# Three clippings of quantised weights: from VectorE's queue to GpSimd's, in a two-layer gated cross-attention kernel

## The chip, the cores and the metric

One core of a Trainium2 chip runs the whole program. The metric is device microseconds of one execution, from the first to the last instruction and what lies around them. The engines are TensorE (PE; its weight loads are PEld), VectorE (DVE), ScalarE (ACT), GpSimd (POOL) and SyncE (SP); each takes its own queue of instructions in order, and semaphores tie the queues together.

## The reference

The input x is (8, 128, 128), a context of the same shape goes with it, and four gated residual steps follow one another:

```
x = x + tanh(g_xattn[0]) * xattn0(layernorm(x), ctx)   # 16 heads of 8, causal mask
x = x + tanh(g_ffn[0])   * ffn0(layernorm(x))          # bit-linear, inner 512
x = x + tanh(g_xattn[1]) * xattn1(layernorm(x), ctx)   # 8 strided keys a head
x = x + tanh(g_ffn[1])   * moe(layernorm(x))           # 16 experts, top 2, and a shared one

def _weight_quant(w):                                  # for w_gate, w_up, w_down of ffn0
    scale = 1.0 / clip(mean(abs(w)), 1e-5)
    return clip(round(w * scale), -1.0, 1.0) / scale
```

The change concerns the clip of `_weight_quant`, once for each of the three weights of ffn0 (each 128x512 numbers as they lie in SBUF).

## The kernel before

The order of each engine's work is written out by hand: a list of calls per engine, in which each call waits for semaphores and issues a few instructions. Batches are numbered n from 0 to 7, and the 16 heads are treated in two halves p of 0 and 1. The first 62 us are the first attention.

For a batch and a half, TensorE makes the scores twice, once by query (`score_masks`, `late_scores`, `early_scores`, L1258 to L1296) and once by key (`transposed_masks`, `early_keys`, `late_keys`, L1258 to L1313). VectorE takes the maxima over the first kind (`top`, two TENSOR_REDUCE at L816) and splits them into two bf16 parts (`split_max`: a CAST at L826, then a subtraction at L828). From batch 3 on (`SPLIT`), the maxima lie in `gmax`, in SBUF; ahead of that they lie in PSUM. TensorE transposes the split maxima (`max_rows`, L1325), ScalarE copies them out (`max_copy`, L505), TensorE subtracts them from the scores by key (`subtract_max`, L1339), ScalarE takes the exponential (`exp`, L512), and TensorE forms the heads (`heads`, L1360). VectorE divides by the sums (`heads_out`, a RECIPROCAL at L796 and a product at L798), TensorE projects (`y_proj`, L1252) and VectorE adds to x (`residual`, L802).

Between these, the weights of the feed-forward are quantised. For the weight m of 0 to 2, ScalarE scales and rounds it by adding a large constant (`weights_scaled`, L490, into `fq32`, semaphore `w_r32`), `weights_clipped` clips it to one step around that constant (L780, in place, semaphore `w_clipd`), and ScalarE subtracts the constant and writes bf16 (`weights_out`, L496, semaphore `w_q`). The weights are read by TensorE in `gate_up`, behind the attention.

ScalarE's list has at the place of interest:

```
            weights_out(0)
            exp(3, 0)
            exp(3, 1)
            max_copy(4, 0)
            weights_scaled(2)
            weights_out(1)
            weights_out(2)
            exp(4, 0)
```

TensorE's `transposed_masks(5, 0)` waits for `exp(4, 0)`, since it writes the bank that this exponential reads. TensorE's `max_rows(3, 1)` waits for `split_max(3, 1)`. GpSimd spreads values (`spread_values`, L319), masks queries (`queries_masked`, L329), adds a bias (`bias_into_x0`, L337), makes each norm's rstd (`rstd_of`, L300 and L303), and later normalises half of x (`late_normalize`, L356), prepares tokens for the second attention (`own_tokens`, L346) and clears a tile (L416).

Of the kernel before, what the change touches and what calls it, by code (L numbers as in the profile page):

```python
# [21 lines left out]
ALU = mybir.AluOpType  # L22
# [7 lines left out]
INNER = 512  # L30
# [11 lines left out]
MAGIC = 1.5 * 2.0 ** 23  # L42
# [13 lines left out]
def build(nc, x, ctxT, aw, fw, lw, sel, ew, out):  # L56
    es = ExitStack()
    with es:
        def sb(name, shape, dt=F32):
            return es.enter_context(nc.sbuf_tensor(name, shape, dt))  # L60

        def sem(name):
            return es.enter_context(nc.semaphore(name))
# [67 lines left out]
        fq32 = sb("fq32", [128, 3 * INNER])  # L131
# [55 lines left out]
        sm = {n: sem(n) for n in names}  # L187
# [6 lines left out]
        def side(t):  # L194

            return slice(HB * t, HB * t + HB)
# [98 lines left out]
        def _(pool):  # L295
            def rstd_of(r, s):

                hs = slice(s * HALF, (s + 1) * HALF)
                pool.wait_ge(sm[f"ln_mv{s}"], HALF * (r + 1))
                nc.gpsimd.tensor_scalar(ve[:, hs], mv[:, :].rearrange("p (b t) -> p b t", t=2)[:, hs, 1], EPS, None,  # L300
                                        ALU.add).then_inc(sm[f"ln_ve{s}"], 1)
                pool.wait_ge(sm[f"ln_ve{s}"], r + 1)
                nc.gpsimd.tensor_tensor(rstd[:, hs], ve[:, hs], mhalf[:, hs], ALU.pow).then_inc(sm[f"ln_rstd{s}"], 1)  # L303
# [8 lines left out]
            def spread_values(s, first, last, done):  # L312

                pool.wait_ge(sm["ld_a2"], 16)
                pool.wait_ge(sm["vz_late_zero" if s else "vz_zero"], 1)
                pool.wait_ge(sm["proj_out"], J_V[s] + 1)
                n = last - first
                for t in range(2):
                    nc.gpsimd.tensor_tensor(  # L319
                        vz[side(t), first:last, :, 16 + DK * t:16 + DK * (t + 1)],  # L320
                        vraw[side(t), first * D:last * D].rearrange("p (b k d) -> p b k d", b=n, d=DK),
                        a[side(t), A_BV:A_BV + D].rearrange("p (k d) -> p k d", d=DK).unsqueeze(1)
                        .to_broadcast([HB, n, 16, DK]), ALU.add).then_inc(sm["v_ok"], 1)
                    pool.wait_ge(sm["v_ok"], done + t + 1)
# [7 lines left out]
            def bias_into_x0(s):  # L332
# [4 lines left out]
                nc.gpsimd.tensor_tensor(xs, xs, gbo[:, :].unsqueeze(1).to_broadcast([128, HALF, D]),  # L337
                                        ALU.add).then_inc(sm["x_bo"], 1)

            def own_tokens(w, s):  # L340

                product, done = ((kb, "k3s"), (vb, "v3s"))[w]
                pool.wait_ge(sm["ld_l"], 16)
                pool.wait_ge(sm["proj_out"], J_RAW + w + 1)
                seen = raw3[:, w, :, s * HALF * KEYS:(s + 1) * HALF * KEYS].rearrange("p i t -> p t i")
                nc.gpsimd.tensor_tensor(product[:, s, :].rearrange("p (t c i) -> p t c i", c=HALF, i=HALF),  # L346
                                        seen.unsqueeze(2).to_broadcast([128, HALF * KEYS, HALF, HALF]),
                                        lws[:, L_SEES:L_SEES + H].rearrange("p (c i) -> p c i", c=HALF).unsqueeze(1)
                                        .to_broadcast([128, HALF * KEYS, HALF, HALF]),
                                        ALU.mult).then_inc(sm[done], 1)  # L350
# [55 lines left out]
            pool.wait_ge(sm['x_bo'], 2)  # L406
            pool.wait_ge(sm['qm_ok'], 2 * HG)
            spread_values(1, HALF, B, 4)
            rstd_of(1, 0)
            own_tokens(0, 0)  # L410
            own_tokens(0, 1)
            own_tokens(1, 0)
            rstd_of(1, 1)
            late_normalize()
# [315 lines left out]
        def _(dve):  # L730
            V = nc.vector
# [42 lines left out]
                                qT[:, s * W:(s + 1) * W].rearrange("p (b t) -> p b t", b=HALF),  # L774
                                a[:, A_MK + v:A_MK + v + 1], None, ALU.mult).then_inc(sm["qm_ok"], 1)

            def weights_clipped(m):

                dve.wait_ge(sm["w_r32"], m + 1)
                V.tensor_scalar(fq32[:, bass.ts(m, INNER)], fq32[:, bass.ts(m, INNER)], MAGIC + 1.0, MAGIC - 1.0,  # L780
                                ALU.min, ALU.max).then_inc(sm["w_clipd"], 1)

            def weight_scales():

                dve.wait_ge(sm["w_sum"], 1)
                V.tensor_scalar(fmean[:, :], bank[4][:, 0:3], 1.0 / (INNER * D), None, ALU.mult).then_inc(sm["w_mean"], 1)
                dve.wait_ge(sm["w_mean"], 1)
                V.tensor_scalar(fclip[:, :], fmean[:, :], QMIN, None, ALU.max).then_inc(sm["w_clip"], 1)
                dve.wait_ge(sm["w_clip"], 1)
                V.reciprocal(fscale[:, :], fclip[:, :]).then_inc(sm["w_scale"], 1)  # L790
                V.tensor_tensor(fdown[:, :], fclip[:, 2:3], tg[:, 2:3], ALU.mult).then_inc(sm["w_deq"], 1)

            def heads_out(n):

                dve.wait_ge(sm["a_PV"], 2 * n + 2)
                V.reciprocal(rl[:, :], bank[6 + n % 2][:, S:2 * S]).then_inc(sm["a_rl"], 1)  # L796
                dve.wait_ge(sm["a_rl"], n + 1)
                V.tensor_tensor(oT[:, :], bank[6 + n % 2][:, 0:S], rl[:, :], ALU.mult).then_inc(sm["a_on"], 1)  # L798
# [11 lines left out]
            def top(n, p):  # L810

                dve.wait_ge(sm["a_S"], 4 * n + 2 * p + 2)
                scored = banks[score_pair(n, p)][:, :].rearrange("p (g k) -> p g k", g=2)[:, :, 0:JW]\
                    .rearrange("p g (w c) -> p g w c", w=2)
                for u, keys in enumerate((slice(0, S), slice(S, PW))):
                    V.tensor_reduce(group_max(n, p)[:, u, :, :], scored[:, :, :, keys], AX.X,  # L816
                                    ALU.max).then_inc(sm["a_mx"], 1)

            def split_max(n, p):

                dve.wait_ge(sm["a_mx"], 4 * n + 2 * p + 2)
                if n:
                    dve.wait_ge(sm["a_mT"], 2 * n + p - 1)
                else:
                    dve.wait_ge(sm["const_ok"], 6)
                V.tensor_copy(split_of(p, 0), group_max(n, p)).then_inc(sm["a_hi"], 1)  # L826
                dve.wait_ge(sm["a_hi"], 2 * n + p + 1)
                V.tensor_tensor(split_of(p, 1), group_max(n, p), split_of(p, 0),  # L828
                                ALU.subtract).then_inc(sm["a_mid"], 1)
# [188 lines left out]
            residual(0)  # L1018
            top(3, 0)
            split_max(3, 0)  # L1020
            weights_clipped(0)
            top(3, 1)
            split_max(3, 1)
            heads_out(1)
            weights_clipped(1)
            top(4, 0)
            residual(1)
            split_max(4, 0)
            heads_out(2)
            top(4, 1)  # L1030
            weights_clipped(2)
            split_max(4, 1)
            dve.wait_ge(sm['a_y'], 3)
            heads_out(3)
# [864 lines left out]
```

## Time and profile before

| | |
|---|---|
| median of 3 runs | 167.19 us (167.15 to 167.4) |
| the profiled execution | 167.12 us |
| its span, first to last instruction | 165.4 us |
| TensorE busy | 153.3 us, 93% |
| VectorE busy | 122.9 us, 74% |
| ScalarE busy | 79.1 us, 48% |
| GpSimd busy | 42.1 us, 25% |

The shares are averages over the whole span. TensorE includes matmuls on a constant tile that only keep it at work (L1171, 18.8 us). The rows further down come from stretches, from single engines' queues and from the chain of work that ended last, which is followed back from the last instruction, at each step to what released it.

### The profile page before, as it was taken

What the parts mean: (1) busy time and instruction counts of PE and PEld (TensorE: products, weight loads), DVE (VectorE), ACT (ScalarE), POOL (GpSimd) and SP (SyncE); (2) the same over time, 40 slices, a digit from 0 to 9 for tenths busy, and PEclk for the clock granted to TensorE, in tenths of its full rate; (3) what the DMA queues carried; (4) which work ended last, traced back from release to release, by engine and by line L of the source; (5) the groups of instructions that cost most, each with busy time, mean ns of one, the idle gap of its engine ahead of it and who ended that gap; (6) DMA issues with size and microseconds to landing.
All of it is one profiled execution on the core that took longest, in us unless ns stands there. A gap on an engine that the chain in (4) does not pass through costs nothing.

```text
span 165.4 us, 5267 instructions
## 1 busy us (share of the span) xinstructions
PE 153.3 (93%) x2206; PEld 107.3 (65%) x2215; DVE 122.9 (74%) x354; ACT 79.1 (48%) x135; POOL 42.1 (25%) x62
## 2 busy tenths in 40 slices
PE   7978999999999999996798779999999999999993
PEld 5636768778788686675485555466784774565673
DVE  6589465899999888999679878759667583745562
ACT  1346698477443367984387735448203412302110
POOL 7833809900030003894510120330003000000000
PEclk9999999999999999999999999999999999999999
DMA  4989000000000000000000000000000000100001
GB/s 128 399 294 400 11 4 6 4 6 4 4 4 4 4 4 4 4 4 0 0 0 0 4 0 0 2 0 0 4 0 0 0 0 4 65 0 0 0 0 63
DMA packets 1895, 5.92 MB, mean 36 GB/s; under 512 B 208, under 2 KB 592, under 8 KB 1744
## 3 DMA queue, kind: packets, MB, share of 16 engines
q1 hardware_dynamic: 1152, 4.01, 6.6%
q10 hardware_dynamic: 720, 1.57, 2.6%
q8 instruction: 17, 0.28, 0.7%
q14 instruction: 6, 0.05, 0.1%
HBM read 5.06 MB, written 0.52 MB: 34 GB/s over the span
## 4 chain that ended last, share of the span: by engine, by line
PE 69%; DVE 17%; ACT 4%; issue 3%; POOL 2%; DMA 2%; another core or an unknown queue 0%; DVEq 0%; ACTq 0%
PE banks L1482 11%; PE banks L1504 11%; PE banks L1477 11%; PE banks L1360 7%; PE banks L1289 5%; PE banks L1258 4%; PE banks L1306 2%; DMA x_all<-in_x 2%; PE banks L1339 2%; DVE ffn_work L874 2%; DVE f_ah L877 2%; POOL rstd L303 2%; PE banks L1494 2%; PE banks L1325 2%; PE banks L1296 1%
## 5 line engine op out<-in xcount | busy, mean ns | idle before, releaser
L584 ACT ACTIVATE vz<-banks 128x512 f32<-128x512 f32 x20 | 11.8, 595 | 25.5 <-PE banks L1477 17.9
L1504 PEld LDWEIGHTS banks<-ews,vz 128*128 128x128 f32 x160 | 19.7, 192 | 4.5 <-issue 3.9
L991 DVE TENSOR_TENSOR vz<-vz,banks 128x512 f32<-128x512 f32 x20 | 13.7, 685 | 11.4 <-PE banks L1494 3.3
L1482 PE MATMUL banks<-nT,ews 128*128 128x512 f32 x40 | 20.5, 597 | 0.2
L1477 PE MATMUL banks<-nT,ews 128*128 128x512 f32 x40 | 20.2, 595 | 0.1
L1504 PE MATMUL banks<-ews,vz 128*128 128x128 f32 x160 | 20.1, 275 | 0.0
L1171 PE MATMUL banks<-idle 128*128 128x256 bf16 x131 | 18.8, 293 | 1.3 <-DVE idle L994 1.2
L982 DVE TENSOR_TENSOR vz<-vz,banks 128x512 f32<-128x512 f32 x20 | 13.5, 681 | 7.3 <-PE banks L1482 5.8
L1171 PEld LDWEIGHTS banks<-idle 128*128 128x128 bf16 x131 | 13.5, 105 | 5.3 <-DVE idle L994 1.2
L512 ACT ACTIVATE pT<-banks 128x768 f32<-128x768 f32 x16 | 12.6, 810 | 7.4 <-PE banks L1339 6.9
L300 POOL TENSOR_SCALAR ve<-mv 128x4 f32<-128x4 f32 x8 | 2.0, 248 | 54.6 <-DVE mv L737 54.5
L816 DVE TENSOR_REDUCE gmax<-banks 128x4 f32<-128x512 f32 (+1 forms) x20 | 10.2, 551 | 1.2 <-PE banks L1296 1.1
L1289 PE MATMUL banks<-km,qT 32*64 32x256 f32 x128 | 10.0, 400 | 0.4 <-ACT qT L437 0.4
L1477 PEld LDWEIGHTS banks<-nT,ews 128*128 128x128 f32 x40 | 6.7, 190 | 5.3 <-issue 4.7
L1482 PEld LDWEIGHTS banks<-nT,ews 128*128 128x128 f32 x40 | 7.2, 190 | 4.6 <-issue 3.3
L796 DVE RECIPROCAL rl<-banks 128x128 f32<-128x128 f32 x8 | 7.6, 955 | 2.5 <-PE banks L1360 1.2
L1306 PE MATMUL banks<-qm,kT 32*64 32x256 f32 x128 | 9.3, 400 | 0.0
L505 ACT ACTIVATE mT<-banks 64x128 bf16<-64x128 f32 x16 | 4.3, 271 | 10.3 <-PE banks L1325 10.0
L816 DVE TENSOR_REDUCE banks<-banks 128x4 f32<-128x512 f32 (+1 forms) x12 | 6.2, 560 | 4.1 <-PE banks L1296 4.0
L1360 PE MATMUL banks<-pT,vz 128*32 128x128 f32 (+1 forms) x256 | 8.6, 250 | 0.0
L303 POOL TENSOR_TENSOR rstd<-ve,mhalf 128x4 f32<-128x4 f32 x8 | 8.4, 1051 | 0.7
L1360 PE MATMUL banks<-pT,ob 128*32 128x128 f32 (+1 forms) x256 | 8.3, 246 | 0.0
(178 smaller groups left out, 314.5 us busy)
## 6 DMA issues: line engine op xcount, KB each, us to landing
ews<-in_ew SPq DMA_DIRECT2D x1, 1928.5 KB, 8.5
fws<-in_fw SPq DMA_DIRECT2D x1, 768.0 KB, 8.0
cT<-in_ctxT ACTq DMA_DIRECT2D x2, 256.0 KB, 5.5
x_all<-in_x SPq DMA_DIRECT2D x2, 256.0 KB, 4.7
lws<-in_lw ACTq DMA_DIRECT2D x1, 449.0 KB, 8.5
sels<-in_sel ACTq DMA_DIRECT2D x1, 320.0 KB, 8.8
a<-in_aw ACTq DMA_DIRECT2D x1, 256.0 KB, 5.1
out_x<-x_all SPq DMA_DIRECT2D x1, 256.0 KB, 2.0
```

The source lines that it names most:

```text
L512: nc.scalar.activation(pT[:, 2 * p:2 * p + 2, :], banks[p][:, :].rearrange("p (g k) -> p g k", g=2)[:, :, 0:JW], ACT.Exp, scale=SCALE).the ...
L584: nc.scalar.activation(e_sil[:, k % 2, :], bank[hidden_bank(2 * k)][:, :], ACT.Silu)\
L816: V.tensor_reduce(group_max(n, p)[:, u, :, :], scored[:, :, :, keys], AX.X, ALU.max).then_inc(sm["a_mx"], 1)
L982: V.tensor_tensor(e_t[:, u, :], e_sil[:, u, :], bank[hidden_bank(2 * k + 1)][:, :], ALU.mult).then_inc(sm["e_tr"], 1)
L991: V.tensor_tensor(e_h[:, u, :], e_t[:, u, :], spread_bank(spread_of(k))[:, :], ALU.mult).then_inc(sm["e_hr"], 1)
L1171: mm(bank[t][:, 0:2 * S], idle[:, 0:128], idle[:, :], start=True, stop=True)
L1289: mm(by_pair(score_bank(n, j)[side(t), 0:JW])[:, :, 0:S], qT[strip(j), n * S + HB:(n + 1) * S], km[strip(j), n, t:HG:2, :], start=False, s ...
L1306: mm(by_pair(bank[j][side(t), 0:JW])[:, :, 0:S], kT[strip(j), n * S:n * S + HB], qm[strip(j), n, t:HG:2, :], start=False, stop=False, skip ...
L1360: last = mm(bank[6 + n % 2][strip(g), out0 + u * HB:out0 + S], held, probs, start=(values and p == 0 and u == 0), stop=(p == 1), skip_grou ...
L1477: mm(bank[hidden_bank(2 * k)][:, :], expert(k % NC)[0], nT4[:, s, :], start=True, stop=True).then_inc(sm["e_gp"], 1)
L1482: mm(bank[hidden_bank(2 * k + 1)][:, :], expert(k % NC)[1], nT4[:, k // NC, :], start=True, stop=True).then_inc(sm["e_up"], 1)
L1504: last = mm(bank[t][:, b * D:(b + 1) * D], e_h[:, u, b * S:(b + 1) * S], expert(c)[2], start=(c == 0 and (b == 0 or s == 1 and b == 2)), s ...
```

## The change

`weights_clipped` is taken out of VectorE's list, where its three calls stood among the batches 3 and 4, and written for GpSimd with the same operation, operands and semaphores. All three calls stand one behind the other in GpSimd's list, behind the second `spread_values` and ahead of the rstd of the second norm.

```
@@ gpsimd
+            def weights_clipped(m):
+
+                pool.wait_ge(sm["w_r32"], m + 1)
+                nc.gpsimd.tensor_scalar(fq32[:, bass.ts(m, INNER)], fq32[:, bass.ts(m, INNER)], MAGIC + 1.0, MAGIC - 1.0,
+                                ALU.min, ALU.max).then_inc(sm["w_clipd"], 1)
...
             spread_values(1, HALF, B, 4)
+            weights_clipped(0)
+            weights_clipped(1)
+            weights_clipped(2)
             rstd_of(1, 0)
@@ vector
-            def weights_clipped(m):
-
-                dve.wait_ge(sm["w_r32"], m + 1)
-                V.tensor_scalar(fq32[:, bass.ts(m, INNER)], fq32[:, bass.ts(m, INNER)], MAGIC + 1.0, MAGIC - 1.0,
-                                ALU.min, ALU.max).then_inc(sm["w_clipd"], 1)
...
             split_max(3, 0)
-            weights_clipped(0)
             top(3, 1)
             split_max(3, 1)
             heads_out(1)
-            weights_clipped(1)
             top(4, 0)
             residual(1)
             split_max(4, 0)
             heads_out(2)
             top(4, 1)
-            weights_clipped(2)
             split_max(4, 1)
```

GpSimd's queue before, from the masked queries to the rstd of the second norm (`fq` in these rows and in the trace's is the tile `fq32`, the number being left out, `full` and `rest` are `full` and `rest1`):

```order
L329 TENSOR_SCALAR qm<-qT,a 128x4x128 x4
L319 TENSOR_TENSOR vz<-rest,a 64x64x8 x2
L300 TENSOR_SCALAR ve<-mv 128x4
L303 TENSOR_TENSOR rstd<-ve,mhalf 128x4
L346 TENSOR_TENSOR kb<-full,lws 128x512 x2
```

The same place of GpSimd's queue in the changed kernel:

```order
L329 TENSOR_SCALAR qm<-qT,a 128x4x128 x4
L319 TENSOR_TENSOR vz<-rest,a 64x64x8 x2
L343 TENSOR_SCALAR fq<-fq 128x512 x3
L300 TENSOR_SCALAR ve<-mv 128x4
L303 TENSOR_TENSOR rstd<-ve,mhalf 128x4
L352 TENSOR_TENSOR kb<-full,lws 128x512 x2
```

The three clippings (L343) stand together between the spread values and the rstd; each still waits for its own `w_r32`.

VectorE's queue before, from the maxima of batch 3, first half, to the split of batch 4, first half:

```order
L816 TENSOR_REDUCE gmax<-banks 128x4 x2
L826 CAST mxs<-gmax 128x2x2x2
L828 TENSOR_TENSOR mxs<-gmax,mxs 128x2x2x2
L780 TENSOR_SCALAR fq<-fq 128x512
L816 TENSOR_REDUCE gmax<-banks 128x4 x2
L826 CAST mxs<-gmax 128x2x2x2
L828 TENSOR_TENSOR mxs<-gmax,mxs 128x2x2x2
L796 RECIPROCAL rl<-banks 128x128
L798 TENSOR_TENSOR oT<-banks,rl 128x128
L780 TENSOR_SCALAR fq<-fq 128x512
L816 TENSOR_REDUCE gmax<-banks 128x4 x2
L802 SCALAR_TENSOR_TENSOR x_all<-banks,tg,x_all 128x128
```

The same place of VectorE's queue in the changed kernel (its lines are numbered three higher):

```order
L819 TENSOR_REDUCE gmax<-banks 128x4 x2
L829 CAST mxs<-gmax 128x2x2x2
L831 TENSOR_TENSOR mxs<-gmax,mxs 128x2x2x2
L819 TENSOR_REDUCE gmax<-banks 128x4 x2
L829 CAST mxs<-gmax 128x2x2x2
L831 TENSOR_TENSOR mxs<-gmax,mxs 128x2x2x2
L799 RECIPROCAL rl<-banks 128x128
L801 TENSOR_TENSOR oT<-banks,rl 128x128
L819 TENSOR_REDUCE gmax<-banks 128x4 x2
L805 SCALAR_TENSOR_TENSOR x_all<-banks,tg,x_all 128x128
```

Both clippings are gone from between the maxima; the third is taken likewise from between the maxima and the split of batch 4, second half. TensorE's and ScalarE's queues are the same as before.

## Rows read from the trace of the kernel before

**Rows 1.** The page: busy us, share of the span and instructions of each engine.

```profile
PE 153.3 (93%) x2206; PEld 107.3 (65%) x2215; DVE 122.9 (74%) x354; ACT 79.1 (48%) x135; POOL 42.1 (25%) x62
```

**Rows 2.** Stretches: length, busy of PE, PEld, DVE, ACT, POOL, granted clock, DMA.

```profile
28.00:44.00 16.00, 15.91 (x527) 12.21 (x527) 14.53 (x38) 9.84 (x18) 5.25 (x4) 1.00 0.03 6
44.00:62.00 18.00, 17.72 (x621) 14.09 (x623) 16.18 (x53) 7.71 (x15) 1.27 (x2) 1.00 0.02 4
```

**Rows 3.** The chain that ended last, 28 to 62 us: start, us, what.

```profile
33.18 0.22 PE banks L1296 x8
...
35.48 0.26 PE banks L1325 x8
35.74 0.23 PE banks L1258 x4
...
43.11 0.82 ACT pT L512
...
43.98 0.41 PE banks L1258 x8
```

**Rows 4.** VectorE in order of time: start, us, line, operation, count, [idle before].

```profile
31.87 0.45 DVE L826 CAST mxs<-gmax 128x8 bf16<-128x8 f32 x1
...
32.49 1.26 DVE L780 TENSOR_SCALAR fq<-fq 128x512 f32<-128x512 f32 x1
33.68 1.01 DVE L816 TENSOR_REDUCE gmax<-banks 128x4 f32<-128x512 f32 x2
34.72 0.17 DVE L826 CAST mxs<-gmax 128x8 bf16<-128x8 f32 x1
34.92 0.17 DVE L828 TENSOR_TENSOR mxs<-gmax,mxs 128x8 bf16<-128x8 f32 x1
...
36.20 0.42 DVE L780 TENSOR_SCALAR fq<-fq 128x512 f32<-128x512 f32 x1
...
39.56 1.01 DVE L816 TENSOR_REDUCE gmax<-banks 128x4 f32<-128x512 f32 x2
40.78 0.43 DVE L780 TENSOR_SCALAR fq<-fq 128x512 f32<-128x512 f32 x1 [0.21 <-ACT fq L490]
```

**Rows 5.** ScalarE in order of time, around the weights.

```profile
31.65 0.81 ACT L490 ACTIVATE fq<-fws,magic,fscale 128x512 f32<-128x512 f32 x1
...
33.88 0.81 ACT L490 ACTIVATE fq<-fws,magic,fscale 128x512 f32<-128x512 f32 x1
...
39.95 0.80 ACT L490 ACTIVATE fq<-fws,magic,fscale 128x512 f32<-128x512 f32 x1
40.66 1.32 ACT L496 ACTIVATE fq<-fq,magic 128x512 bf16<-128x512 f32 x2
```

**Rows 6.** GpSimd in order of time, around 31 to 48 us and 74 to 76.

```profile
31.20 2.27 POOL L319 TENSOR_TENSOR vz<-rest,a 64x512 f32<-64x512 f32 x2
47.70 0.23 POOL L300 TENSOR_SCALAR ve<-mv 128x4 f32<-128x4 f32 x1 [14.22 <-DVE mv L737]
...
74.01 1.52 POOL L346 TENSOR_TENSOR vb<-full,lws 128x512 f32<-128x512 f32 x1
75.47 0.95 POOL L416 MEMSET wT<- 128x1024 bf16 x1
```

**Rows 7.** GpSimd's groups: busy us, mean ns of one, idle before.

```profile
L329 POOL TENSOR_SCALAR qm<-qT,a 128x512 f32<-128x512 f32 x4 | 6.2, 1568 | 4.7 <-ACT qT L437 4.7
L356 POOL TENSOR_SCALAR ffn_work<-x_all,mv,rstd 128x128 f32<-128x128 f32 x4 | 3.1, 799 | 0.1
...
L300 POOL TENSOR_SCALAR ve<-mv 128x4 f32<-128x4 f32 x8 | 2.0, 248 | 54.6 <-DVE mv L737 54.5
```

**Rows 8.** VectorE in order of time, one row at 74.87 us.

```profile
74.87 1.57 DVE L847 TENSOR_SCALAR f_a<-f_a 128x4 f32<-128x4 f32 x1
```

**Rows 9.** GpSimd's rstd and the VectorE instruction that waited for it.

```profile
79.43 1.04 POOL L303 TENSOR_TENSOR rstd<-ve,mhalf 128x4 f32<-128x4 f32 x1
...
80.58 1.11 DVE L745 TENSOR_SCALAR full<-x_all,mv,rstd 128x128 f32<-128x128 f32 x4 [1.56 <-POOL rstd L303]
```

## The prediction

> **What bounds the kernel now.** I read the page first: the row of busy shares has TensorE at 93% and VectorE at 74% [rows 1]. An average over a kernel of several stages says little about one place, so the next view is the table by stretches for the time in which the three clippings lie. From 28 to 44 us TensorE is busy 15.91 of 16.00 us, at a granted clock of 1.00, and VectorE 14.53 us [rows 2]. TensorE is the bound there; VectorE runs close behind it and feeds it. The reader is to see how little room is left: all that a relief of VectorE could give back in these 16 us is TensorE's idle time, 0.09 us (0.28 us in the 18 us behind).
>
> Third, the chain of work that ended last. Around 35 us it runs from matmul to matmul without a hole; at 43.11 it leaves TensorE for one ScalarE instruction, an exponential of 0.82 us, and returns at 43.98 [rows 3]. Those are the two places at which this change can touch the end. At 35.48 TensorE multiplies the row maxima (`max_rows`, four matmuls for each half of the heads, so the second half begins at about 35.6); it needs the split that VectorE finishes with the CAST at 34.72 and the subtraction of 0.17 us at 34.92, ending at 35.09 [rows 4]. That is half a microsecond of slack. At 43.98 TensorE needs the exponential, and ScalarE's queue holds the last `weights_out` right ahead of it [rows 5]. There the slack is nothing, and 1.1 us for `weights_out` itself (its pair ended at 40.66 + 1.32 = 41.98, the exponential began at 43.11).
>
> **The change, part by part.** *Removed:* three VectorE instructions of 1.26, 0.42 and 0.43 us [rows 4], 2.1 us. They lie under TensorE's matmuls, so they are worth at most TensorE's 0.09 us of idle time [rows 2]; I put 0. The first was 0.8 us longer than its sisters, to which I come back.
>
> *Added:* three GpSimd instructions, in a stretch where that engine stood idle for 14.2 us, behind the spreading of the values (31.20 + 2.27 = 33.47) and ahead of the row at 47.70 [rows 6]. Queued behind them is the rstd of the next norm, whose input comes at 47.7 anyway; so nothing on GpSimd is late.
>
> *Their length, D,* is on no row. Two rows are near [rows 7]. `queries_masked` is as large (128x512, f32) but has one operation: 1.57 us. `late_normalize` has two operations, as the clipping has, on a quarter of the elements: 0.80 us. With the 0.25 us that 4 elements take as the fixed part, that is 4.4 ns an element, and 2.5 us for 512. Each row is like the clipping in one respect and unlike it in another, so I take the middle, 2.0 us, and keep 1.57 and 2.5 as the ends.
>
> Of this length the Trainium skill would say less: "GPSIMD Engine Reference", section 3.1 (elementwise cycle accounting), has 512 elements measured at 769 ns in its best loop. By that D would be 0.8 us and the sum 0 (rival 3); the row of `queries_masked`, a one-input instruction of that size, has twice as much.
>
> *The first wait.* Two rows show VectorE held up while GpSimd works. The CAST at 31.87 took 0.45 us in place of 0.17, and the clipping behind it 1.26 us in place of 0.42, ending at 33.75, while GpSimd ran from 31.20 to 33.47 [rows 4, 6]. Far later a VectorE instruction on 4 elements (L847) took 1.57 us, from 74.87 to 76.44, while GpSimd ran one instruction from 74.01 to 75.53 and the next, with no wait between them, from 75.47 to 76.42 [rows 6, 8]. It came free 0.02 us behind the second one: not at the border of the two. So a short VectorE instruction that reads and writes SBUF waits for GpSimd, and a GpSimd instruction queued directly behind another leaves it no gap.
>
> Now the changed order. The first clipping's input is ready (ScalarE's step at 31.65), so it runs from 33.47 to 35.47. The second's input is ready at 33.88 + 0.81 = 34.69 [rows 5], before the first has ended, so it follows without a gap, to 37.47. VectorE, freed of its clipping, starts the maxima of the second half once their scores are there (33.40 [rows 3]) and wants to issue the CAST about 1.04 us later, between 34.5 and 34.7: in the first clipping. Held as at 74.87, it ends at about 37.5, and the subtraction ends 0.2 us later, at 37.7. TensorE waited for that at 35.6: **2.1 us lost** (D = 1.57: 36.84, 1.2 us; D = 2.5: 38.7, 3.1 us). TensorE takes its queue in order, so all behind it moves along.
>
> Why those VectorE instructions were held stands in the Trainium skill, "SBUF — State Buffer", section "Who interferes with whom": one port pair belongs to GpSimd and to VectorE's two-port modes, as an exclusive lock. The same section says that who issues first has it, by which the CAST would go ahead of the second clipping; the row at 74.87 went the other way. What it would give is the first rival.
>
> *The second wait.* Relative to TensorE the third clipping keeps its place: its input ends at 39.95 + 0.80 = 40.75, it starts at 40.8 and ends at 42.8. An engine that waits for GpSimd starts 0.11 us after its end (80.47 to 80.58 [rows 9]), so `weights_out(2)` runs from 42.9 for 0.7 us, and the exponential that was due at 43.11 starts at 43.6: **0.5 us lost** (D = 1.57: 0.1; D = 2.5: 1.0). TensorE has no other work in its queue at that place, as the chain shows.
>
> *Sum:* 0 + 2.1 + 0.5 = 2.6 us, with ends of 1.3 and 4.1. Nothing later gives it back: from 44 to 62 us TensorE is busy 17.72 of 18.00 us, and the feed-forward's chain starts from its last heads. The profiled execution took 167.12 us (span 165.4), the median is 167.19, so 0.07 lies between them. That makes **169.8 us** (168.4 to 171.3 by D).
>
> **Rivals.**
> 1. *The CAST slips in between the two clippings.* For it: at 32.32 a CAST did end at the border of two GpSimd instructions [rows 4, 6]; against it, the second of those waits for the first to be done, which leaves a gap, and the clippings have no such wait on one another. The CAST is then through at 35.5 and the subtraction at 35.7: 0.1 us, plus 0.5: 167.8 us (D = 1.57: 167.3; D = 2.5: 168.8).
> 2. *The CAST isn't held at all* (it writes only 8 elements a row), and the ScalarE wait alone remains: 0.5 us, 167.7. Against it is the 0.45 us at 31.87.
> 3. *Not slower: the clippings are short.* If D is under 1.2 us the first ends at 34.67, the CAST goes, and the second can't start before 34.7; under 1.5 us `weights_out(2)` ends in time for 43.11 as well. That is 167.2 us. Against it is 1.57 us for one operation; for it, that minimum and maximum against constants need no scalar read from SBUF.
> 4. *The relief shows:* 0.1 us at most by TensorE's idle time, and 0.4 if the stretch to 62 us is counted: 166.8.
> 5. *The third clipping holds a CAST too.* The CAST of the next batch wants to go at 39.56 + 1.04 = 40.6 and the third clipping starts at 40.8, so 0.2 us decides. Lost, it costs up to D in place of the 0.5: 171.3, or more with a long D.
>
> By the Trainium skill ("SBUF — State Buffer", the same section) a VectorE instruction with two SBUF inputs also waits for a GpSimd instruction that reads SBUF. In the first rival the subtraction, which has two, would then wait for the second clipping after all, and the time would be the forecast's; no row before shows that for so long a GpSimd instruction.
>
> **How the numbers follow.** Forecast 0.52; rival 1: 0.22 (of which 0.06, with a short D, can't be told from no change); rival 2: 0.06 (0.01); rival 3: 0.13; rival 4: 0.04, rival 5: 0.03. A measurement of this kernel tells about 0.2%, 0.33 us, from no change. Faster by more: 0.04. Within: 0.13 + 0.06 + 0.01 = 0.20. Slower: 0.76. The range reaches from rival 1 with a short clipping to the forecast's upper end and a little of rival 5: 167.3 to 171.6; left out are rivals 3 and 4 and the far end of 5, 0.20. The forecast's own range is 168.4 to 171.3.
>
> **What would show it.** The three GpSimd rows: D between 1.6 and 2.5 us, the second directly behind the first. VectorE's CAST behind the maxima of batch 3, second half: some 3 us long, ending with the second clipping (rival 1: with the first; rivals 2 and 3: 0.17 us). TensorE then has a wait of about 2 us before its `max_rows`, named after VectorE's subtraction, where it had none. ScalarE's third L496 row (L505 in the new file) starts late and the exponential behind it directly follows. From 62 us on the two traces are the same, moved by the sum. I am wrong if D is under 1.2 us, if the port comes free at the border of two instructions, or if TensorE's granted clock, 1.00 throughout, falls after the stall, which none of these rows prices.

## The result, and the profile after

The kernel with the change took 168.06 us (median of 20 runs, 167.58 to 169.67); the kernel before, run beside it, 167.26 (20 runs, 166.72 to 169.34). The ratio is 1.005, with a 95% interval of 1.0034 to 1.0065: slower by 0.8 us, between 0.6 and 1.1. The forecast was 2.6 us. (Here and below the ratios and their intervals leave out runs in a slower state of the chip; the medians and ranges do not.) The profiled execution took 167.92 us with a span of 165.9 (before: 167.12 and 165.4), so 0.5 of its 0.8 us lie in the span; the other 0.3 lie around it, where no row stands.

First the busy row of the page after, which answers to [rows 1], and the two stretches of [rows 2] (length, busy of PE, PEld, DVE, ACT, POOL, granted clock, DMA).

```profile
PE 153.7 (93%) x2206; PEld 107.3 (65%) x2215; DVE 121.1 (73%) x351; ACT 79.3 (48%) x135; POOL 43.9 (26%) x65
```

```profile
28.00:44.00 16.00, 15.91 (x527) 12.20 (x530) 12.73 (x35) 9.97 (x18) 7.10 (x7) 1.00 0.02 6
44.00:62.00 18.00, 17.72 (x622) 14.08 (x624) 16.17 (x53) 7.70 (x15) 1.26 (x2) 1.00 0.01 4
```

In the stretch of the clippings VectorE is relieved of 1.8 us (14.53 to 12.73), GpSimd has 1.85 more, and TensorE's busy time is 15.91 us, as it was. Up to 62 us the change neither cost nor gave anything. GpSimd's timeline after (start, us, line, operation, count, idle before) says why:

```profile
31.18 2.28 POOL L319 TENSOR_TENSOR vz<-rest,a 64x512 f32<-64x512 f32 x2
33.55 0.62 POOL L343 TENSOR_SCALAR fq<-fq 128x512 f32<-128x512 f32 x1
34.77 0.62 POOL L343 TENSOR_SCALAR fq<-fq 128x512 f32<-128x512 f32 x1 [0.60 <-ACT fq L499]
40.82 0.63 POOL L343 TENSOR_SCALAR fq<-fq 128x512 f32<-128x512 f32 x1 [5.43 <-ACT fq L499]
```

A clipping takes 0.62 us. The first ends at 34.17, the second waits until 34.77 for ScalarE, and so there is no unbroken run. VectorE, the rows that answer to [rows 4]:

```profile
33.47 1.02 DVE L819 TENSOR_REDUCE gmax<-banks 128x4 f32<-128x512 f32 x2 [0.97 <-PE banks L1296]
34.53 0.17 DVE L829 CAST mxs<-gmax 128x8 bf16<-128x8 f32 x1
34.73 0.17 DVE L831 TENSOR_TENSOR mxs<-gmax,mxs 128x8 bf16<-128x8 f32 x1
...
40.59 0.17 DVE L829 CAST mxs<-gmax 128x8 bf16<-128x8 f32 x1
```

The CAST lies in the gap between two clippings and takes its 0.17 us, 0.2 us earlier than before; the one of 40.59 is through 0.06 us before the third clipping. ScalarE (answering to [rows 5]) and the chain (to [rows 3]):

```profile
40.64 1.56 ACT L505 ACTIVATE fq<-fq,magic 128x512 bf16<-128x512 f32 x2
43.09 0.81 ACT L521 ACTIVATE pT<-banks 128x768 f32<-128x768 f32 x1 [0.89 <-PE banks L1339]
```

```profile
35.47 0.25 PE banks L1325 x8
...
43.09 0.82 ACT pT L521
...
43.96 0.41 PE banks L1258 x8
```

The last `weights_out` ends at 42.20 in place of 41.98 and the exponential still begins at 43.09, 0.02 us ahead of its old time. The chain is that of before.

So the loss arises behind the attention, at places that the diff doesn't touch. Here are GpSimd's products from layer 1 on, before and then after:

```profile
64.52 3.01 POOL L346 TENSOR_TENSOR kb<-full,lws 128x512 f32<-128x512 f32 x2 [15.48 <-ACT full L453]
67.94 1.53 POOL L346 TENSOR_TENSOR vb<-full,lws 128x512 f32<-128x512 f32 x1 [0.40 <-ACT full L453]
```

```profile
64.50 3.01 POOL L352 TENSOR_TENSOR kb<-full,lws 128x512 f32<-128x512 f32 x2 [15.56 <-ACT full L462]
68.25 1.53 POOL L352 TENSOR_TENSOR vb<-full,lws 128x512 f32<-128x512 f32 x1 [0.74 <-ACT full L462]
```

The first product (`kb`) starts at the same time; the second (`vb`) starts 0.31 us later. It is put down to ScalarE, but that copy ended at 67.79 before and at 67.78 after. The chain of after shows the hole behind it (start, us, what):

```profile
67.41 0.37 ACT full L462
67.78 0.03 issue
67.81 0.02 POOLq L350
67.83 0.43 issue
68.25 1.53 POOL vb L352
...
71.22 3.15 POOL ffn_work L362 x4
```

GpSimd's sequencer has handled the wait at 67.83 and then for 0.43 us waits for nothing that the profile shows (before: 0.09). All that follows is on the chain, through the four `late_normalize` rows to VectorE, and it arrives 0.3 us late there: the reduction at 74.46, before at 74.15. A second such hole stands on VectorE. The rows of after, and then the one of before:

```profile
74.46 0.69 DVE L847 TENSOR_REDUCE f_a<-ffn_work 128x4 f32<-128x512 f32 x1 [0.36 <-POOL ffn_work L362]
...
108.21 1.12 DVE L754 TENSOR_SCALAR full<-x_all,mv,rstd 128x128 f32<-128x128 f32 x4 [0.51 <-POOL rstd L303]
```

```profile
74.15 0.69 DVE L844 TENSOR_REDUCE f_a<-ffn_work 128x4 f32<-128x512 f32 x1
...
107.54 1.12 DVE L745 TENSOR_SCALAR full<-x_all,mv,rstd 128x128 f32<-128x128 f32 x4 [0.15 <-POOL rstd L303]
```

From 0.31 us the lag has grown to 0.67. The rstd that this instruction waits for (1.04 us) began at 106.71, before at 106.40, so VectorE follows it after 0.46 us in place of 0.11.

### The profile page after: what moved, and what is told of

Its sections match the earlier page's. It is cut to its first block, busy times and chain, and to the rows that moved or that the text cites. A ratio compares the mean times of both kernels' runs of the same rounds, so it can differ in the third digit from the quotient of the medians.

```text
span 165.9 us, 5267 instructions
## 1 busy us (share of the span) xinstructions
PE 153.7 (93%) x2206; PEld 107.3 (65%) x2215; DVE 121.1 (73%) x351; ACT 79.3 (48%) x135; POOL 43.9 (26%) x65
## 3 DMA queue, kind: packets, MB, share of 16 engines
q10 hardware_dynamic: 720, 1.57, 2.7%
## 4 chain that ended last, share of the span: by engine, by line
PE 69%; DVE 11%; POOL 9%; ACT 4%; issue 4%; another core or an unknown queue 0%; DVEq 0%; POOLq 0%; ACTq 0%
PE banks L1482 11%; PE banks L1504 11%; PE banks L1477 11%; PE banks L1360 7%; PE banks L1289 5%; PE banks L1258 4%; POOL rstd L303 3%; PE banks L1306 2%; PE banks L1339 2%; POOL ffn_work L362 2%; PE banks L1494 2%; PE banks L1325 2%; POOL vz L388 2%; PE banks L1296 1%; PE banks L1192 1%
```

## The experiments

**The theory (R).** The sequencer of an engine, the part that hands it its instructions, stops for some 0.35 us at one fixed place of its list, whatever instruction stands there. On GpSimd that is ahead of the 47th instruction in the changed kernel's trace (behind the 68th record, when the sequencer's own are counted), on VectorE ahead of the 270th (behind the 319th record). Where the engine is still busy with an earlier instruction, the stop is hidden; directly behind a wait that ends last it is paid. The change makes GpSimd's list three longer ahead of that place and VectorE's three shorter, so that another instruction comes to stand there: on GpSimd the `vb` product (44th before, 47th now), on VectorE the normalising (273rd before, 270th now). The rival is that the delays come from the clippings themselves: from where they run, or from what they leave the ports and queues.

Three kernels move the lists alone. `pad` is a tile that nothing reads.

**a1**: the changed kernel with one tiny GpSimd instruction far ahead, so that the `vb` product becomes the 48th.

```
+            for c in range(1):
+                nc.gpsimd.memset(pad[:, c:c + 1], 0.0)
             rstd_of(0, 1)
```

> The changed kernel with one more tiny GpSimd instruction (a clear of a spare column, in GpSimd's idle time at 8 to 10 us). Theory R (a pause of some 0.35 us stands at a fixed place in each engine's list, whatever instruction comes there; the change moved GpSimd's list by three, so that the pause falls right behind the wait at 67.8 us): one instruction more moves the pause ahead of that wait, under the running product; the first vb product starts at about 67.9 instead of 68.25, the max behind the late normalising at 74.15 instead of 74.46, and the span is 0.3 us shorter than the changed kernel's 165.9: 165.6; time about 167.75, ratio to before 1.003. Rival C (the clippings on GpSimd themselves cost it, by the port or by their wait): vb still at 68.25, span 165.9, 168.06 us, ratio 1.005.

**a2**: the changed kernel with one tiny VectorE instruction ahead of its clear of `vz`, so that the normalising becomes the 271st.

```
+            for c in range(1):
+                V.memset(pad[:, 4 + c:5 + c], 0.0)
```

> The changed kernel with one more tiny VectorE instruction ahead of its first long clear. Theory R: VectorE's list became three shorter, so its pause falls on the first normalising instruction behind the wait for the rstd at 107.75 us (start 108.21, 0.46 behind the rstd, 0.10 before the change); one instruction more puts it under the product ahead of that wait: 0.10 again, and the span 0.2 us shorter than 165.9: 165.7; time about 167.85. Rival C: the 0.46 stays, 165.9 and 168.06.

**a3**: both.

> The changed kernel with both extra instructions. Theory R: both pauses are covered again, span 165.4 or 165.3 (before: 165.4), time within 0.2% of the kernel before, 167.3. Rival C: 165.9 and 168.06, ratio 1.005.

GpSimd's `vb` product and VectorE's normalising, in a1, a2 and a3:

```profile
67.93 1.53 POOL L353 TENSOR_TENSOR vb<-full,lws 128x512 f32<-128x512 f32 x1 [0.41 <-ACT full L465]
107.91 1.12 DVE L757 TENSOR_SCALAR full<-x_all,mv,rstd 128x128 f32<-128x128 f32 x4 [0.51 <-POOL rstd L304]
```

```profile
67.99 1.55 POOL L353 TENSOR_TENSOR vb<-full,lws 128x512 f32<-128x512 f32 x1 [0.73 <-ACT full L463]
107.59 1.11 DVE L755 TENSOR_SCALAR full<-x_all,mv,rstd 128x128 f32<-128x128 f32 x4 [0.16 <-POOL rstd L304]
```

```profile
67.82 1.52 POOL L353 TENSOR_TENSOR vb<-full,lws 128x512 f32<-128x512 f32 x1 [0.40 <-ACT full L465]
107.42 1.11 DVE L757 TENSOR_SCALAR full<-x_all,mv,rstd 128x128 f32<-128x128 f32 x4 [0.15 <-POOL rstd L304]
```

The idle times in brackets are what to read. One more instruction on GpSimd takes the hole from GpSimd alone (0.74 to 0.41, VectorE still 0.51); one more on VectorE takes it from VectorE alone (0.51 to 0.16, GpSimd still 0.73); with both, both are gone and the clippings still on GpSimd. The clippings' place is not the cause of the holes. How much each hole costs at the end can be read from the spans, but the start of the `kb` product differs by up to 0.29 us between these executions for reasons of the first 60 us, so I take the span from there on (subtracted before rounding):

| kernel | span, us | `kb` starts | the rest | hole on GpSimd | hole on VectorE |
|---|---|---|---|---|---|
| before | 165.36 | 64.52 | 100.84 | no | no |
| after | 165.86 | 64.50 | 101.36 | yes | yes |
| a1 | 165.55 | 64.52 | 101.03 | no | yes |
| a2 | 165.40 | 64.24 | 101.16 | yes | no |
| a3 | 165.24 | 64.41 | 100.82 | no | no |
| b2 | 165.45 | 64.28 | 101.17 | yes | no |

By pairs that differ in one hole, the one on GpSimd costs 0.32 to 0.35 us at the end (b2 and a2 against before and a3, after against a1) and the one on VectorE 0.19 to 0.21 (a1 against before and a3, after against a2). The second isn't on the chain that ended last, but it reaches TensorE: a1's matmuls lie 0.11 us behind those of a3 up to 109.1 us and 0.32 us from L1421 on, which reads the normalised `full`. The timed ratios to the kernel before are 1.0012 (0.9983 to 1.0042), 1.0023 (0.9991 to 1.0055) and 1.0017 (0.9986 to 1.0047), 12 runs of each (medians 167.51, 167.74 and 167.29 us, before 167.34). All three hold 1, where that of the changed kernel didn't, but they overlap its interval too, and they can't tell one of the three from another. For that the rows above must do.

One part of the loss does go with the clippings. The time of a run less its span has a median of 1.9 to 2.0 us in every kernel with the clippings on GpSimd (after, a1, a2, a3, and d1 below), with or without holes, and of 1.7 to 1.8 in every one with them on VectorE (before, and b1 and d2 below). So some 0.2 us around the span came with the move and isn't brought back by the extra instructions; what makes it isn't shown.

**b1 and b2**: the same from the other side. The kernel before, clippings on VectorE, with three tiny GpSimd instructions ahead of `rstd_of(0, 1)`: the `vb` product becomes the 47th, as in the changed kernel.

```
+            for c in range(3):
+                nc.gpsimd.memset(pad[:, c:c + 1], 0.0)
             rstd_of(0, 1)
```

> The kernel before, clippings on VectorE, with three tiny GpSimd instructions more in its idle time at 8 to 10 us. Theory R: GpSimd's pause falls right behind the wait at 67.8 us, as in the changed kernel: vb product at about 68.25, span 0.3 us longer than 165.4: 165.7; time about 167.6, ratio 1.002, without any clipping moved. Rival C: no change, 165.4 and 167.26.

It measured 1.0036 (1.0004 to 1.0068, median 167.8 us of 12 runs). The execution that was profiled, one of the twelve, took 813.59 us (span 811.9), of no use for tenths of a microsecond; over the other eleven the median span is 165.9 us, that of the kernel before beside it 165.6. So the same kernel was profiled again:

> The kernel of b1_before_pool3 once more, for a trace in an undisturbed execution. Theory R: GpSimd's first vb product starts about 0.45 us after ScalarE's copy ends (0.15 in the kernel before), the maximum behind the late normalising 0.3 us later than 74.15, span about 165.7. Rival C: 0.15, 74.15, 165.4.

```profile
68.05 1.52 POOL L347 TENSOR_TENSOR vb<-full,lws 128x512 f32<-128x512 f32 x1 [0.75 <-ACT full L456]
...
107.63 1.12 DVE L748 TENSOR_SCALAR full<-x_all,mv,rstd 128x128 f32<-128x128 f32 x4 [0.16 <-POOL rstd L304]
```

The hole is there, 0.75 us of idle time in place of 0.40, though no clipping has moved; VectorE's, whose list is the old one, is not. The `kb` product of this execution began at 64.28, so the absolute times that were expected are 0.2 us off, and the span was expected 0.3 us longer than it came out; the rest behind `kb`, in the table, is 0.33 longer than that of before.

**c1**: what the length of a clipping depends on, and whether an unbroken run would have held the CAST (theory H, the prediction's first wait). Four more clippings between the first and the second (into `kb` and `vb`, unused then), and six other GpSimd instructions at 49 us, into tiles unused then; the kernel still computes the same. A theory S said that the slow GpSimd instructions of [rows 7] are slow for their scalars, which are read from SBUF.

```
             weights_clipped(0)
+            src = fws[:, 0:512]
+            for dst in (kb[:, 0, :], kb[:, 1, :], vb[:, 0, :], vb[:, 1, :]):
+                nc.gpsimd.tensor_scalar(dst, src, MAGIC + 1.0, MAGIC - 1.0, ALU.min, ALU.max)
             weights_clipped(1)
             weights_clipped(2)
             rstd_of(1, 0)
+            k0, k1 = a[:, A_MK:A_MK + 1], a[:, A_MK + 1:A_MK + 2]
+            nc.gpsimd.tensor_scalar(n4[:, 0, :], src, 3.0, None, ALU.mult)
+            nc.gpsimd.tensor_scalar(n4[:, 1, :], src, k0, None, ALU.mult)
+            nc.gpsimd.tensor_scalar(nT4[:, 0, :], src, k0, k1, ALU.subtract, ALU.mult)
+            nc.gpsimd.tensor_scalar(nT4[:, 1, :], src, 3.0, 2.0, ALU.subtract, ALU.mult)
+            nc.gpsimd.tensor_scalar(kq[:, 0, :], src, MAGIC + 1.0, MAGIC - 1.0, ALU.min, ALU.max)
...
```

> The changed kernel with four more clippings of the same size (into tiles that are free then) between the first and the second, with no wait among them, so that GpSimd works without a gap from 33.55 to about 37.3 us over the CAST that VectorE wants to issue at 34.53; and six single instructions in GpSimd's idle time behind 49 us that differ in one respect each. Theory H (the prediction's step: a short VectorE instruction on SBUF is held to the end of an unbroken run of GpSimd): the CAST ends at about 37.2, TensorE waits some 1.7 us ahead of its max_rows, and all later stages of the attention move by that. Rival B (it slips in at the border of two instructions): the CAST ends by about 35.0 and TensorE waits for nothing. On the lengths: theory S (a scalar that is read from SBUF makes the instruction slow) expects 0.62 us at 512 elements for every form with constants, one operation or two, and 1.5 us or more with one or two scalars from SBUF; the rival that minimum and maximum are quick operations expects the form with constants but subtract and multiply to be as slow as the others.

GpSimd and then VectorE in c1:

```profile
33.83 0.61 POOL L343 TENSOR_SCALAR fq<-fq 128x512 f32<-128x512 f32 x1
34.53 1.32 POOL L418 TENSOR_SCALAR kb<-fws 128x512 f32<-128x512 f32 x2
35.92 1.29 POOL L418 TENSOR_SCALAR vb<-fws 128x512 f32<-128x512 f32 x2
37.27 0.61 POOL L343 TENSOR_SCALAR fq<-fq 128x512 f32<-128x512 f32 x1
...
49.20 1.50 POOL L423 TENSOR_SCALAR n<-fws 128x512 f32<-128x512 f32 x1
50.69 1.57 POOL L424 TENSOR_SCALAR n<-fws,a 128x512 f32<-128x512 f32 x1
52.24 2.08 POOL L425 TENSOR_SCALAR nT<-fws,a 128x512 f32<-128x512 f32 x1
54.30 1.95 POOL L426 TENSOR_SCALAR nT<-fws 128x512 f32<-128x512 f32 x1
56.32 0.61 POOL L427 TENSOR_SCALAR kq<-fws 128x512 f32<-128x512 f32 x1
```

```profile
34.81 0.36 DVE L839 CAST mxs<-gmax 128x8 bf16<-128x8 f32 x1
35.21 0.17 DVE L841 TENSOR_TENSOR mxs<-gmax,mxs 128x8 bf16<-128x8 f32 x1
...
50.31 0.42 DVE L839 CAST mxs<-gmax 128x8 bf16<-128x8 f32 x1
50.77 0.63 DVE L841 TENSOR_TENSOR mxs<-gmax,mxs 128x8 bf16<-128x8 f32 x1
...
52.51 0.52 DVE L839 CAST mxs<-gmax 128x8 bf16<-128x8 f32 x1
...
56.50 0.46 DVE L839 CAST mxs<-gmax 128x8 bf16<-128x8 f32 x1
```

S falls: a multiplication takes 1.50 us with a constant and 1.57 with a scalar from SBUF, two operations 1.95 and 2.08. What is short is minimum and maximum against constants: 0.61, a third of the other two-operation form on the same elements. H falls too: GpSimd works on until 37.88 with no gap over 0.1 us, but the CAST, issued at 34.81, came free at 35.17, at the border of the first two extra instructions (the first ended at 35.15, the second began at 35.21). TensorE's longest wait for the subtraction was 0.2 us, and the run cost nothing: c1 was 0.28 us behind the changed kernel ahead of it, at 29 us, and still is at VectorE's maxima of 37.14 (36.86 there).

The long instructions behind 49 us did cost something. They held VectorE up for 0.2 to 0.5 us at a time, never to the end of GpSimd's work at 57.84: the CASTs of 50.31 and 56.50 came free at a border (50.73 and 56.96, GpSimd's at 50.71 and 56.93), two instructions inside one, as far as GpSimd's spans are exact: at 51.40 in that of 50.69 to 52.26, at 53.03 in that of 52.24 to 54.32. TensorE waited 0.8 us for VectorE's maxima there, in two places where the changed kernel has no such wait, and `kb` began at 65.62 in place of 64.50. The one run took 168.6 us (span 166.7), with 11 us more work for GpSimd. It bears R out as well: with the longer GpSimd list its hole is gone from the `vb` product (0.41, the 57th), and VectorE's, at the 270th, stays (0.51).

**d1 and d2**: does the relief of VectorE bring anything when the holes are out of the way? On the chain of both kernels stands the 1.57 us of [rows 8], held by the last GpSimd instructions of [rows 6]. d2 is the kernel before with the second of these, the clear of `wT`, moved to directly behind the second `spread_values`, where GpSimd is idle; d1 is the changed kernel with the clear directly behind the third clipping, and a2's pad. (GpSimd's list ahead of the `vb` product is one longer by it, as in a1.)

```
             spread_values(1, HALF, B, 4)
+            nc.gpsimd.memset(wT[:, :], 0.0).then_inc(sm['wT_zero'], 1)
...
             own_tokens(1, 1)
-            nc.gpsimd.memset(wT[:, :], 0.0).then_inc(sm['wT_zero'], 1)
```

> The changed kernel with GpSimd's clear of wT moved from behind the last vb product (75.78) to directly behind the third clipping, where GpSimd stands idle, and one tiny VectorE instruction more at its start. Theory R: the moved clear also moves GpSimd's pause ahead of the wait at 67.8, so 0.3 us come back, and the VectorE instruction brings back 0.2. Beside it VectorE's instruction on 4 elements at 75.2, which waits for vb and for the clear (1.57 us), now waits for vb alone: some 0.6 us, up to 0.95 less on the chain. Span about 164.5 to 164.9, time about 166.4 to 166.8, faster than both. If that instruction isn't on the chain by so much, 165.4 and 167.3.

> The kernel before, clippings on VectorE, with the clear of wT moved to directly behind the second spread_values: what the clear's move is worth without the change. Expected 0.5 to 0.95 us shorter than before: span 164.5 to 164.9, as d1_wT_early_dve1, since the clippings themselves cost and bring nothing; if moving the clippings brings something of its own, d1 is faster than this one.

The row of d1, and that of d2:

```profile
74.87 0.69 DVE L851 TENSOR_SCALAR f_a<-f_a 128x4 f32<-128x4 f32 x1
```

```profile
74.62 0.69 DVE L847 TENSOR_SCALAR f_a<-f_a 128x4 f32<-128x4 f32 x1
```

Both have 0.69 us in place of 1.57, and the spans are 164.5 and 164.2 (164.5 to 164.9 were expected of both). d1 measured 0.9966 (0.9942 to 0.999; 166.33 us), d2 0.9954 (0.9929 to 0.9979; 166.08 us, before 166.94). Both are faster than the kernel before that ran beside them; the changed kernel, slower than before by 0.5%, wasn't among these runs. From `kb` on, with the clippings on GpSimd or on VectorE, the span is 99.94 and 99.96 us, 0.88 less than that of before. So within the span the move has nothing of its own to give, as TensorE's 15.91 us in the stretch said, and the gain is the clear's; most of the 0.25 us between the two medians lies around the span (1.93 and 1.77 us).

## Why the prediction was wrong

It said slower, and it came out slower, but for another reason. Both waits that it added up were not there, and the loss that was there was not in it. That 168.06 us lies inside its range of 167.3 to 171.6 is luck, and so is the direction. (The lower end by D, 168.4, is a slip: 167.19 + 1.3 is 168.5.)

- *The relief, 0:* right. VectorE's 1.8 us left TensorE's 15.91 us as they were.
- *The length of a clipping, D = 2.0 us with ends of 1.57 and 2.5:* **the step that failed.** It is 0.62 us. I worked out D from rows of GpSimd with other operations; for subtraction and multiplication 2.0 would have been right (1.95 and 2.08 in c1), for minimum and maximum against constants no row of before stood. The ends of D let nothing below 1.57 in, though rival 3 named the very difference. The Trainium skill's figure ("GPSIMD Engine Reference", section 3.1: 512 elements in 769 ns in its best loop) was nearer for the clipping, which is shorter still; the other four forms of c1 with 512 elements took longer than it.
- *The first wait, 2.1 us:* not there. With D = 0.62 the CAST meets no clipping. And c1 speaks against the step itself: a CAST came free at the first border, as rival 1 had it, the subtraction behind it took its usual 0.17 us, and under instructions of 1.5 to 2.1 us no VectorE instruction was held for more than 0.5 us longer than usual. By that, D = 2.0 would have cost some tenths, not 2.1 us; no run had such a clipping. I generalised one row, the instruction held across two GpSimd instructions in [rows 6, 8].
- *The second wait, 0.5 us:* not there; `weights_out` ended 0.9 us ahead of the exponential.
- *Rival 3, no change:* its condition, D under 1.2 us, held, and so did what it said of the attention: up to 62 us nothing changed. Its time, 167.2 us, failed with the sentence "from 62 us on the two traces are the same", which all cases shared.
- *What took the place:* two stops of a sequencer, uncovered by the shift of two instruction lists: one on GpSimd at 67.8, one on VectorE at 107.8, each some 0.35 us, together 0.5 us of span. Taken away one by one, and GpSimd's put into the kernel before, they behaved as places in a list. Of the measured 0.8 us, 0.2 to 0.3 lie around the span; they came with the move, and what makes them stays open. The prediction put nothing there.

Open is also what stops the sequencer. It may be the fetching of the next instructions: the Trainium skill ("Runtime: NRT & Kernel Launch", the section on instruction fetch mechanics) has each engine's instruction memory refilled in blocks while it runs, at a cost that it calls mostly hidden. Both kernels' pages list two queues of kind "instruction", the smaller of them (q14) with 6 packets and 0.05 MB, and the packet times that the traces keep tie it to the holes. In all six holes a packet of 8 KB starts at one distance behind the instruction that was late: 0.63 to 0.64 us behind the start of `vb` (after, a2, b2) and 0.66 to 0.67 behind that of the normalising (after, a1, c1). In a1, a3 and d1, where `vb` is the 48th, a packet starts 1.10 to 1.13 us behind the start of `kb`, where after, a2 and b2 have none. The packets come behind the stop, and no run varied the fetching: that the stops are at a fixed place of the list is shown, that they are the fetching is only argued. The time around the span may be of the same kind: the last packet of this queue starts 1.14 to 1.16 us behind the span in before, b2 and d2, and 1.76 to 1.83 in the six traces with the clippings on GpSimd. Not tried was what let VectorE's instruction of [rows 8] be held past the first of two GpSimd instructions, where those of c1 weren't.

## What to carry to other kernels

Price a GpSimd instruction by its operation, not by its shape: look for a row with the same operation, and where there is none, let the range reach well below the rows of other operations; here the factor was three. When an edit adds or removes instructions in an engine's list, a loss of a few tenths of a microsecond can show far from it: look for a first instruction behind a wait whose idle time has grown by some 0.35 us with its releaser on time, and try one instruction more. Before work is moved off a busy engine, read whether the engine that bounds the stretch ever waits for it; here it waited 0.09 us in 16.

## What the runs showed of the hardware

- GpSimd, 128x512 f32, one input: minimum and maximum by constants 0.61 to 0.63 us; one multiplication 1.50 by a constant and 1.57 by a scalar from SBUF; subtraction and multiplication 1.95 and 2.08.
- A stop of some 0.35 us (idle time 0.32 to 0.36 longer) at one fixed place of GpSimd's list and one of VectorE's: seen wherever an instruction right behind a wait was GpSimd's 47th (after, a2, b2) or VectorE's 270th (after, a1, c1), and not where the same instruction had another number.
- A VectorE CAST of 128x8 (0.17 us alone) that is issued while GpSimd works took 0.36 to 0.52 us in c1, and came free at a border of two GpSimd instructions (35.17, 50.73, 56.96) or within one (53.03), not at the end of the run. The Trainium skill ("SBUF — State Buffer", "Who interferes with whom") gives the shared ports to whoever issues first for the whole instruction; the three CASTs that ended at a border agree with it, the one that ended at 53.03 within GpSimd's instruction of 52.24 to 54.32 doesn't, as far as GpSimd's spans are exact.
- The clear of `wT` behind a product of GpSimd had cost VectorE 0.88 us (1.57 to 0.69) on the chain.
